# Moving a sample's attention input, projections and stacks into the setup of a four-stage diffusion-transformer kernel, and taking the pivot out of the turned column

**Profiler page.** The page is one execution under the profiler, slowest core; times in us unless marked ns, Lnnn a source line. Parts: engine busy times, 40 slices in busy tenths (PEclk is TensorE's granted clock), DMA queues, the critical chain, the costliest instruction groups (busy, mean ns, idle before and its releaser), DMA issues. The chain is left out here.

```text
span 2103.9 us, 49860 instructions
## 1 busy us (share of the span) xinstructions
PE 1967.8 (94%) x16599; PEld 1754.2 (83%) x16599; DVE 1210.3 (58%) x2720; ACT 1120.0 (53%) x1932; POOL 1003.5 (48%) x1031
## 2 busy tenths in 40 slices
PE   4785799999999999899999999999999999999997
PEld 2553589999899988789899899998789998998986
DVE  6874466546556475556556465575565565564641
ACT  4232455564655645554655656645555656656552
POOL 1002345545455554645455454554655554554534
PEclk9797899999999999999999999999999999999998
DMA  6523443332333323432333323333433323333320
GB/s 171 139 79 118 126 117 87 100 99 80 104 89 94 99 78 105 146 106 78 108 93 90 95 84 105 97 82 101 137 89 90 98 81 106 96 90 93 86 80 26
DMA packets 138971, 207.34 MB, mean 99 GB/s; under 512 B 35700, under 2 KB 96274, under 8 KB 137822
## 3 DMA queue, kind: packets, MB, share of 16 engines
q1 hardware_dynamic: 111582, 169.78, 29.0%
q10 hardware_dynamic: 25040, 29.18, 4.9%
q0 software_dynamic: 2256, 7.17, 1.3%
HBM read 99.51 MB, written 20.82 MB: 57 GB/s over the span
## 5 line engine op out<-in xcount | busy, mean ns | idle before, releaser
L2070 DVE TENSOR_REDUCE maxima<-scores 128x4 f32<-128x1024 f32 x384 | 460.4, 1222 | 186.1 <-PE scores L1819 181.0
L1411 POOL TENSOR_TENSOR hidden<-g_full,hidden 128x512 fp32r<-128x512 f32 (+1 forms) x240 | 280.4, 1177 | 358.4 <-ACT hidden L1647 357.1
L1604 ACT ACTIVATE probs<-scores 128x1024 f32<-128x1024 f32 x384 | 383.1, 1027 | 95.4 <-PE pv_ps L1856 56.8
L1881 PE MATMUL mlp_ps<-h_mlp,w_up 128*128 128x256 f32 (+1 forms) x3024 | 410.0, 288 | 9.5 <-ACT hidden L1647 5.4
L1881 PEld LDWEIGHTS mlp_ps<-h_mlp,w_up 128*128 128x128 f32 (+1 forms) x3024 | 381.0, 190 | 40.4 <-issue 20.1
L1736 PE MATMUL mlp_ps<-w_down,hidden 128*128 128x288 f32 x2592 | 388.8, 295 | 0.0
L1736 PEld LDWEIGHTS mlp_ps<-w_down,hidden 128*128 128x128 f32 x2592 | 369.4, 188 | 18.1
L1819 PE MATMUL scores<-k_stack,q_stack 108*128 108x512 f32 x768 | 241.3, 406 | 20.8 <-DMA k_stack<-qk 18.2
L1842 PE MATMUL scores<-q_stack,k_stack 110*128 110x256 f32 x1536 | 245.7, 292 | 3.6 <-ACT probs L1604 2.4
L1842 PEld LDWEIGHTS scores<-q_stack,k_stack 110*128 110x128 f32 x1536 | 207.8, 191 | 32.5 <-issue 18.9
L1594 ACT ACTIVATE neg_max<-att_ps 16x256 fp32r<-16x256 f32 x48 | 17.9, 373 | 387.3 <-PE att_ps L1829 387.3
(11 more groups left out here) (230 smaller groups left out, 2849.6 us busy)
## 6 DMA issues: line engine op xcount, KB each, us to landing
q_stack<-qk SPq DMA_DIRECT2D x144, 180.0 KB
k_stack<-qk SPq DMA_DIRECT2D x288, 90.0 KB
inv_sum<-inv_scratch ACTq DMA_DIRECT2D x192, 128.0 KB, 2.6
k_stack<-qk SPq DMA_DIRECT2D x288, 54.0 KB
x_mid<-out_x SPq DMA_DIRECT2D x48, 288.0 KB, 4.2
out_x<-x_out SPq DMA_DIRECT2D x48, 288.0 KB, 3.1
x_in<-out_x SPq DMA_DIRECT2D x47, 288.0 KB, 3.9
q_stack<-qk SPq DMA_DIRECT2D x144, 72.0 KB
```

Source lines behind the costliest of these rows:

```text
L1411: tt(out, full, high.bitcast(F32), ALU.subtract).then_inc(signal, 1)
L1604: evict(probs[:, u % 4, :, :, :], scores[u % 2][:, :, :, :], ACT.Exp, scale=SCALE)\
L1881: last = mm(up_bank[n % 2][:, (m % 2) * T:(m % 2 + 1) * T], w[:, m * P:(m + 1) * P], h, start=count == 0, stop=count == 6)
L2070: nc.vector.tensor_reduce(out=maxima[:, :, :, u], in_=scores[u % 2][:, :, :, :], axis=AX.X, op=ALU.max).then_inc(s_max, 1)
```

**Timings so far.**

| what | value |
|---|---|
| time of the kernel, median of 3 runs | 2103.78 us (2101.53 to 2105.81) |
| the profiled execution: its own time / its span | 2105.64 / 2103.9 us |
| mean granted TensorE clock | 0.969 |
| TensorE busy | 1967.8 us, 94% |
| VectorE busy | 1210.3 us, 58% |
| ScalarE busy | 1120.0 us, 53% |
| GpSimd busy | 1003.5 us, 48% |
| in the first 140 us, TensorE / VectorE busy | 91.07 / 111.07 us |
| from 140 to 240 us, TensorE / VectorE busy | 67.53 / 39.41 us |

**Task.**

```python
# L0: P is 288 x 64
U, _ = jnp.linalg.qr(P)
v = silu(cond) @ W.T + b                      # 64 * 63 / 2 numbers for each sample
A = zeros(16, 64, 64); A[iu, ju] = v; A[ju, iu] = -v
R = expm(A)
z = x @ U
x = x + (z @ R - z) @ U.T
# L1, L2, L3, each with weights of its own
shift_a, scale_a, gate_a, shift_m, scale_m, gate_m = split(silu(cond) @ W_ada + b_ada, 6)
h = layernorm(x) * (1 + scale_a) + shift_a
q, k, v = split_heads(h @ W_qkv + b_qkv)
x = x + gate_a * (softmax(q @ k.T * 18**-0.5) @ v @ W_proj + b_proj)
h = layernorm(x) * (1 + scale_m) + shift_m
x = x + gate_m * (gelu(h @ W_fc1 + b_fc1) @ W_fc2 + b_fc2)
```

**Modification.**

- Start: the identity is loaded second on the SyncE queue and `unit` is copied from it by VectorE; before, two transfers on the ScalarE queue brought it.
- Pivot: the turned column now covers row `i` too, and its first element is the pivot. The instruction that computed the pivot alone is gone, and the reciprocal and the norms read the turned column.
- Inputs and modulations: the inputs' transposes move to other phases and alternate between banks. The modulation of layer 1 is computed in phase 6, that of layer 2 in the last phase, that of layer 3 before the third rotation.
- First sample: the transposes, the modulation, the projections and the stacks of sample 0 move from the prologue of the layers into the setup, among the rotations. Its stacks are issued on three queues (SyncE q, GpSimd and ScalarE k). The input statistics of sample 1 move too, and its load from memory goes.
- The prologue keeps, in this order on TensorE, the transposes of sample 1, the score units of sample 0 and the maxima. The memory of `w_ada` of layer 2, of `powers` and of `odd` is shared with tiles of the layers.

```diff
@@ sync
             sp.dma_start(p_nat[:, :, :], dram["p_nat"]).then_inc(s_p, 16)
+            sp.dma_start(ident[:, :], dram["ident"]).then_inc(s_ident, 16)
             sp.dma_start(cond[:, :, :], dram["cond_t"]).then_inc(s_cond, 16)
...
+            store_rotated(range(4))
+            sp.wait_ge(s_rows, 2 * L)
...
+            store_rotated(range(4, 9))
+            sp.wait_ge(early["s_qk_lo"], 3)
+            early["query_stack"](sp, "a")
+            early["query_stack"](sp, "b")
+            store_rotated(range(9, B))
             sp.wait_ge(s_gates_st, 16 * TILES)
@@ gpsimd
+            pool.wait_ge(early["s_qk_lo"], 3)
+            pool.wait_ge(early["s_kinit"], KEY_ROWS_SET)
+            for j, par in KEYS_OF_POOL:
+                early["key_stack"](pool, "a", j, par, early["s_first_keys"])
+            for j, par in KEYS_OF_POOL:
+                early["key_stack"](pool, "b", j, par, early["s_first_keys"])
@@ scalar
-                act.dma_start(unit[h, cols], dram["ident"][0:R, 0:R]).then_inc(s_unit, 16)
                 act.dma_start(low[h, cols], dram["lower"][:, 1, :]).then_inc(s_low, 16)
...
+                if k in (6, LAST):
+                    mod_rows_out(k // LAST)
+                    mods_out(k // LAST)
...
+            g_out(0)
+            g_out(1)
+            g_out(2)
+            mod_rows_out(2)
+            g_out(3)
+            act.wait_ge(s_mods, 8)
+            act.wait_ge(early["s_tr_a"], 1)
+            for c in range(2):
+                A(h_full[:, c, :], bank_of(INPUT_BANKS[0])[:, c * T:(c + 1) * T], ACT.Identity,
+                  scale=mods[:, 2, c, 0:1], bias=mods[:, 0, c, 0:1]).then_inc(early["s_h_a"], 1 + c)
+            mods_out(2)
+            for n in range(4, NPAIR):
+                g_out(n)
+            for n in range(QK_USES):
+                qk_high(n)
+            act.wait_ge(early["s_qk_lo"], 3)
+            act.wait_ge(early["s_kinit"], KEY_ROWS_SET)
+            for j, par in KEYS_OF_SCALAR:
+                early["key_stack"](act, "a", j, par)
+            act.wait_ge(early["s_init"], 2)
+            for kt in range(2):
+                act.wait_ge(early["s_v_ps"], kt + 1)
+                A(v_sb[:, kt, :, 0:HD], ...)
+            for j, par in KEYS_OF_SCALAR:
+                early["key_stack"](act, "b", j, par)
@@ tensor
-        PAIRS = {2: (0,), 3: (1,), 4: (2, 3), 5: (4,), 6: (5,), 7: (6,), 8: (7,)}
+        INPUTS = {2: (0, 1, 2), 3: (3, 4), 4: (5, 6, 7), 5: (8, 9), 6: (10, 11), 7: (12, 13), 8: (14, 15)}
...
+                    if k == 6 and i == 6:
+                        modulation_rows(0)
+                    if k == 6 and i == 8:
+                        modulation_columns(0)
                 if k == LAST:
-                    modulation_rows(0)
-                    modulation_columns(0)
+                    modulation_rows(1)
+                    modulation_columns(1)
...
-            modulation_rows(1)
             pe.wait_ge(s_c_t, 1)
...
             rotation(0)
             rotation(1)
+            differences(0, 1)
+            modulation_rows(2)
+            rotation(2)
+            differences(2)
+            rotation(3)
+            differences(3)
+            modulation_columns(2)
+            input_transposes()
+            differences(4)
+            rotation(4)
+            differences(5)
+            rotation(5)
+            differences(6)
+            qk_tiles(0)
+            rotation(6)
+            differences(7)
+            qk_tiles(1)
+            rotation(7)
+            differences(8)
+            qk_tiles(2)
+            differences(9)
+            values(0)
+            differences(10)
+            values(1)
+            differences(*range(11, B))
@@ vector
-                V.scalar_tensor_tensor(out=pivot[h, n:n + 1], in0=alpha, scalar=sign[h, n:n + 1], in1=norm[h, n:n + 1],
-                                       op0=ALU.mult, op1=ALU.add).then_inc(s_pivot, 1)
...
+                n, h, rows = WIDE * k + i, halves_of(k), slice(i, ROWS)
...
+                V.scalar_tensor_tensor(out=turned_rows(k, i, rows), in0=column_of(k, i)[h, rows], scalar=sign[h, n:n + 1],
+                                       in1=norm_col[h, k % 2, rows, i], op0=ALU.mult, op1=ALU.add).then_inc(s_turn, 1)
...
             rotated(0)
+            statistics(0)
             rotated(1)
+            deviations(0)
+            rotated(2, 3)
+            x_hats(0)
+            rotated(4, 5)
+            third_chunk()
+            other_chunks()
+            rotated(6)
+            statistics(1)
+            deviations(1)
+            rotated(7)
+            qk_low(0)
+            x_hats(1)
+            rotated(8)
+            qk_low(1)
+            rotated(9)
+            qk_low(2)
+            rotated(*range(10, B))
@@ layers, prologue of TensorE
             def prologue():
-                attention_transposes(0, v_before=False)
                 pe.wait_ge(s_init, 5)
-                weights_ready("w_in", 0, "v")
-                for n in range(QK_USES):
-                    qk_tiles(0, n, m_between=False)
-                values(0, 0)
-                values(0, 1)
                 attention_transposes(1)
                 for u in range(8):
                     score_unit(0, u)
```

More of the change, by code:

```diff
@@ L467, in _ @@
                     powers_out(1)
-                for n in PAIRS.get(k, ()):
-                    pair_out(n)
+                for s in INPUTS.get(k, ()):
+                    transposed_out(s)
+                    if s % 2:
+                        in_space_out(s // 2)
                 if k == 2:
@@ L554, in transposed @@
                 pe.wait_ge(s_x[x_group(s)], 16)
[L555 to L557 removed]
+                pe.wait_ge(s_xt, 2 * max(s - 1, 0))
+                if s == 1:
+                    pe.wait_ge(s_v, 4)
+                if s % 2 and s > INPUTS[6][-1]:
+                    pe.wait_ge(s_rows, 2)
                 for c in range(NCH):
+                    bank = x_banks(s)[c // 2]
+                    if c == 2:
+                        pe.wait_ge(s_xt, 2 * s)
+                        pe.wait_ge(s_z, s // 2)
                     for t in range(2):
[L560 removed]
+                        last = nc.tensor.transpose(bank[0:KC, (c % 2) * T + t * P:(c % 2) * T + (t + 1) * P],
                                                    x_all[:, s, t, c * KC:(c + 1) * KC], ident[:, :])
@@ L688, in rotation, with differences @@
                 halves(xt_ps[:, n % 2, 0:C], f_c[:, n, :], u_t[:, :]).then_inc(s_g_ps, 1)
[L690 to L697, removed]
+            def differences(*samples):
+                for s in samples:
+                    pe.wait_ge(s_g, s // 2 + 1)
+                    for t in range(2):
+                        i, h = 2 * s + t, slice(s % 2 * R, (s % 2 + 1) * R)
+                        users = [j for j in range(i) if D_BANKS[j] == D_BANKS[i]]
+                        if users:
+                            pe.wait_ge(s_out, users[-1] + 1)
+                        elif D_BANKS[i] in (4, 5):
+                            pe.wait_ge(s_g, NPAIR)
+                        mm(bank_of(D_BANKS[i])[:, 0:C], z_all[h, s // 2, t * P:(t + 1) * P], g_rot[h, s // 2, :],
+                           start=True, stop=True).then_inc(s_d_ps, 1)
@@ new lines, in input_transposes @@
+            def input_transposes():
+                x_hat = early["x_hat"]
+                pe.wait_ge(early["s_xhat"], 4)
+                pe.wait_ge(s_out, 4)
+                for bank, chunks in zip(INPUT_BANKS, ((0, 1), (2,))):
+                    for c in chunks:
+                        for t in range(2):
+                            width = P if c < 2 else KC
+                            last = nc.tensor.transpose(bank_of(bank)[0:width, (c % 2) * T + t * P:(c % 2) * T + (t + 1) * P],
+                                                       x_hat[:, t, c * P:c * P + width], ident[:, :])
+                    last.then_inc(early["s_tr_a"], 1)
@@ new lines, in qk_tiles @@
+            def qk_tiles(n):
+                if n == 0:
+                    pe.wait_ge(early["s_init"], 2)
+                    pe.wait_ge(early["s_v_low"], 6)
+                    pe.wait_ge(early["s_h_a"], NCH)
+                    pe.wait_ge(early["s_hhi_a"], NCH)
+                    pe.wait_ge(early["s_hlo_a"], 1)
+                    pe.wait_ge(early["s_hst_a"], 1)
+                    pe.wait_ge(s_mods, 8 * L)
+                    pe.wait_ge(s_rows, 2 * L)
+                tiles, _, _ = early["qk_part"](n)
+                for m in range(tiles.start, tiles.stop):
+                    cols = slice(m * QK_ROWS, m * QK_ROWS + early["qk_rows_of"](m))
+                    for count, (w, h) in enumerate(early["channel_steps"](early["w_in"], h_att)):
+                        last = mm(bank_of(TILE_BANKS[n])[0:cols.stop - cols.start, (m % 2) * T:(m % 2 + 1) * T], w[:, cols], h,
+                                  start=count == 0, stop=count == 6)
+                last.then_inc(early["s_qk_ps"], 1)
```

(117 more changed lines are left out.)

262 lines of the change are left out of this document (129 added, 133 removed).

**Estimate beforehand.** The setup, some 211 us ahead of unchanged layers, was taken to set the gain, with TensorE not its limit. Terms 4 + 9 + 4 + 8 = 25 us off 2103.8 gave 2079 us, range 2067 to 2091.

**Outcome.** The kernel needs nearly the same time, 0.25% less.

The changed kernel takes 2095.66 us (2090.0 to 2100.16, 13 runs) against 2100.75 us (2096.16 to 2105.81, 13 runs) for the kernel before: a ratio of 0.9975, 95% interval 0.9967 to 0.9984. That is 5 us less, not the 25 forecast. The forecast of 2079 us also started from a median of 3 runs, 2103.78 us, which 13 runs put 3 us lower.

What follows compares the result with a forecast made beforehand.

Steps and rivals of the forecast that it cites:

- the term of the first sample: Setup, sample 0 from rotated input to negated maxima: projected among the differences, 54 us instead of 62, 8 us off.
- the block boundary: Between setup and layers: said to come behind the first sample's stacks, with the scores behind it; still 54 us counted.
- Issuing on three queues: First sample's stacks in the setup, issued on three queues instead of one; part of the 8 us taken off there.
- The start: Beginning of the setup: VectorE's 7.25 us idle until the identity lands at 9.33 us is shortened; 4 us off.
- The pivot: Elimination in the setup: 71 columns each lose a 0.14 us instruction, 9.9 us, less some 1 us; 9 us off.
- the seventh block: Elimination: the first modulation adds TensorE work here; with a reciprocal's wait, some 1 us set against the pivot's gain.
- The tail: End of the elimination: the second modulation moves ahead from between the reflector products on TensorE; 4 us off.
- The slower side: Strongest way to a slower kernel: three delays together give back over 25 us, ending at 2108 us; chance of slower 0.02.
- The projections: Slower case, setup: in order among rotations on the same engines, they hold up the outputs of all sixteen samples.
- A transfer in flight: Slower case, setup: the earlier phases wait for inputs that are still in flight; no separate size given.
- The weight conversions behind the later boundary: Slower case, first layer: conversions queued behind the later block boundary reach it late; no separate size given.

**Why the prediction was wrong.**

The forecast was a gain of 25 us; the medians gave 5.1 in one comparison and 9.6 in the other, the traces 10 to 14 up to the first maxima. The step that failed is the term of the first sample: its move into the setup was to shorten the way from its rotated input to its score maxima from 62 to 54 us, 8 us off, and gave about none. From its rotated input to its maxima the kernel before takes 61.3 us and the changed one 65.0 and 59.2 in two traces; with the move alone taken back it is 61.7, and that launch takes 0.9950 of the kernel before, the change 0.9975 and 0.9952. In the two traces 14.9 and 11.3 us of the 25 are missing, and this term misses 11.7 and 5.9 of them. The main cause is that all scores now wait at the block boundary until the last queue in front of it has been issued: the maxima come 33 to 34 us behind the first query transfer instead of 28.

**The mechanism, the block boundary.** The prediction said that the boundary now comes behind the stacks and still counted 54 us from the input to the maxima. What it didn't do was to add up the queue that reaches the boundary last. SyncE issues 12 query transfers in 14.5 us and 7 stores in 4.3 us, and until 186.3 us no engine begins the layers; VectorE is idle for 13.6 us before it. In the six traces in which the boundary stands behind the stacks, it comes anywhere from 15.7 to 19.7 us behind the first query transfer, and the maxima always 14.3 to 14.6 us behind it. Before, the scores began 10.4 us behind the first query transfer, among the issuing; now 22.4 us behind it. So the maxima follow the first query after 34.3 and 33.2 us instead of 27.8, a loss of 5.5 to 6.6 us. What was won ahead of it (the projections run among the rotations: 30.7 and 26.0 us from input to first query instead of 33.5) was spent there. Moving only the seven stores to ScalarE's queue took 4.1 and 2.5 us off that stretch, and on one chip the launch took 2088.2 us with them moved and 2093.2 without.

**Issuing on three queues.** The prediction issued the stacks on three queues and set no price on that. SyncE alone issued the same 12 query transfers in 2.86 + 6.88 = 9.7 us (with the move taken back). With ScalarE and GpSimd issuing the keys beside it they took 14.5 us: 9.9 for the first six and 4.5 for the last six. The Trainium skill, page Perfetto Trace Analysis, section DMA Instruction — HWDGE (DVE, Sync), says that the profiled time of such an instruction holds its wait for a descriptor block that sequencers share. The slower first transfers agree with that, but not the longest, of 2.71 us: it began at 173.8 us, when ScalarE and GpSimd had issued nothing since 172.1. The core's 16 DMA engines were then still 79% busy with the transfers under way; at 18% a query transfer took 0.75 us. What held these issues is not shown. With the six small query pieces given to GpSimd and the stores to ScalarE, SyncE's six large ones took 11.35 us, ScalarE's seven stores 8.96 us instead of SyncE's 4.29, and nothing was gained over moving the stores alone.

**The start (the identity loaded earlier), forecast at 4 us.** The first product came 5.5 us earlier, but only 3.4 us of that and of the pivot's first 23 columns survive: the skew rows' matrix (`a_pos`) starts at 42.02 instead of 45.45 us. The prediction set nothing against the gain for this path. In the kernel before `a_pos` was reached without a wait, but with no slack either: the last load of the rows was issued at 43.38 us and `a_pos` started 2.07 us later, and in the changed kernel, where it waits, it is 2.08 us (39.94 to 42.02). The rows go through memory in four trips, one behind the other; the first was stored at 13.7 us and loaded back only at 27.8, with the DMA engines 98% busy from 15 to 30 us. That path became the slower one, with 5.1 us of wait.

**The pivot (one instruction less in each of 71 columns) and the seventh block, forecast at 9 us.** The 0.14 us for each column was right (a column fell from 1.31 to 1.18 us in the second block), but only columns behind the wait for the skew rows count: with the instruction put back the elimination ended 5.3 and 6.3 us later than in the two traces of the change, not 9.9. The modulation moved into the seventh block put its copies ahead of the norms on ScalarE, and VectorE waited 2.4 us for them, where 1 us had been set aside for everything of that kind. Start and elimination together gave 9.5 and 10.5 us at the end of the elimination instead of 13.

**The tail (the second modulation moved out from between two products), forecast at 4 us.** From the end of the elimination to the rotated input it fell from 11.8 to 7.4 us where TensorE had its full clock: 4.4 us. Part of that is luck, for the kernel before was granted only 0.72 from 138 to 144 us. In another trace of the changed kernel it was 10.6 us, with 0.50 granted from 132 to 136 us.

**The slower side.** Three things were named as the way to a slower kernel. The projections did hold up the outputs: the last sample was ready at 172.8 us instead of 166.4, but it was the issuing behind it that set the boundary. A transfer in flight did cost (the 5.1 us), though it was that of the skew rows and not of the input samples, for which TensorE waited 0.3 us. The weight conversions behind the later boundary cost nothing: from the maxima to the end 1892.9 us before, 1892.7 after.

What stays open: the traces show 10 us where the first 13 runs of each show 5.1, and the execution profiled before (2105.64 us) lay 4.9 us above its median. The pivot's 5 to 6 us at the end of the elimination aren't found in that kernel's median (2096.1 us). Two traces of one program differ by 3.7 us at the maxima (200.95 and 197.29) and by 3.5 us from there to the end, so effects of that size can't be placed more exactly with them.

**What to carry to other kernels.**

When work is moved ahead of a point where all engines meet, add up for each queue what it still has to issue there; the queue that ends last sets the time of the meeting, and transfers that used to be issued while others computed are now waited for by all. An instruction that waits for nothing isn't thereby free of a deadline: look when its operand landed before you count an earlier arrival as gain. Don't divide an issue time by the number of queues: measure the pace with the others issuing too.

**What the runs showed of the hardware.**

- Issuing a transfer took longer when other engines had transfers to issue in the same stretch: 0.81 us each for SyncE's 12 query transfers alone (9.74 / 12), 1.21 us when two other queues issued keys during the first 5.5 us (14.47 / 12), and 1.89 us for the six larger ones with three queues at work (11.35 / 6), which alone took 0.85 (5.10 / 6, in the kernel before). A store of 288 KB took 0.61 us alone (4.29 / 7), 1.12 and 1.28 us on ScalarE's queue, in part beside SyncE's (7.87 / 7 and 8.96 / 7).
- The slow stretch outlasts the other queues' issuing: a transfer of 18 KB took 2.71 us to issue at 173.8 us, 1.7 us after their last one ended, with the DMA engines 79% busy; the same form took 0.70 us at 180.4. A busy share alone doesn't do it: with the engines 97 to 100% busy from 182 to 186 us, stores were issued in at most 0.8 us each.
- The same program runs the same stretch at either TensorE clock: 26.0 us at full clock and 30.7 us with 0.52 granted from 144 to 158 us, although TensorE was busy through all of that window. Behind it, from 158 to 167 us, the clock was at full level again. In the second trace of the same program the clock was at half from 132 to 136 us instead.
